# Score rows written and loaded by SyncE, projection weights in four other buffers, two first compares on ScalarE, output weights in four transfers

## The edit

- SyncE writes the score rows to `a_rows` and reads them back, both for head 0 and head 1; its instructions for this stand between the loads of the adjacency blocks 7, 8 and 11. Before, ScalarE issued the write and head 0's load, and SyncE loaded head 1's rows after the last projection.
- The four blocks of the projection weights lie in parts of `others`, `Nm` and `S8`, and no longer in `rows[1]`. The multiplication of the weights with a1 and a2 is one instruction per block.
- The last block of `S8` holds a weight block, so it isn't filled by VectorE: GpSimd sets it to zero after the last projection and adds both adjacency blocks to it by transfers. There are 34 pieces, 6 before head 2's weighted values; before, 32 and 4.
- ScalarE makes two of the 16 masks of head 0, VectorE 14. ScalarE's evictions of the front stand in another order.
- The output weights come in four transfers, each issued after the one before has landed.

```diff
...
 COMP = 2
-FRONT_PIECES = 4
+FRONT_PIECES = 6
+PIECES = 2 * NB + 2
 PER_HEAD = 2
+NACT0 = 2
 NACT1 = 14
...
         xT = seq[:, :, :, :].rearrange("p b h c -> p b (h c)")[:, :, 0:D].rearrange("p b (k i) -> p b k i", k=KB)
-        W = rows[:, 1, :].rearrange("p (k n) -> p k n", k=KB)
+        W = [others[:, 0, :].bitcast(fp32), others[:, 1, :].bitcast(fp32),
+             Nm[:, :, :].rearrange("p b c -> p (b c)")[:, 0:D], S8[:, NB - 1, :].bitcast(fp32)]
         wtmp = big[:, 32 * K:48 * K].bitcast(fp32).rearrange("p (s k n) -> p s k n", s=2, k=KB)
...
         s_half = sem("s_half")
+        s_zero = sem("s_zero")
         s_code = sem("s_code")
...
         def times_a(engine, s, done):
-            engine.tensor_tensor(wtmp[:, s, :, :].rearrange("p k (h d) -> p (k h) d", d=DH),
-                                 W.rearrange("p k (h d) -> p (k h) d", d=DH),
-                                 a12[:, s, :].unsqueeze(1).broadcast_to((P, KB * H, DH)),
-                                 ALU.mult).then_inc(done, 1)
+            for k in range(KB):
+                engine.tensor_tensor(wtmp[:, s, k, :].rearrange("p (h d) -> p h d", d=DH),
+                                     W[k].rearrange("p (h d) -> p h d", d=DH),
+                                     a12[:, s, :].unsqueeze(1).broadcast_to((P, H, DH)), ALU.mult).then_inc(done, 1)
         def bank_of(n):
...
             for k in range(KB):
-                sp.dma_start(W[:, k, :], w_seq[k * P:(k + 1) * P, :]).then_inc(w_in[k], 16)
+                sp.dma_start(W[k], w_seq[k * P:(k + 1) * P, :]).then_inc(w_in[k], 16)
             sp.dma_start(a12[:, 0, :], a1.rearrange("(o d) -> o d", o=1).broadcast_to((P, DH))).then_inc(a12_in, 16)
...
                 load_x(sp, q)
+
+            def first_rows(h):
+
+                for q in range(RQ):
+                    at = slice(q * (N // RQ), (q + 1) * (N // RQ))
+                    sp.dma_start(rows[:, h, at], a_dram[h:h + 1, at].broadcast_to((P, N // RQ))).then_inc(rows_in[h], 16)
+
             for b in range(NB):
...
                 sp.dma_start(stage[:, b % NST, :], near_v[b]).then_inc(adj_in[b % NST], 16)
-            sp.wait_ge(seq_mm, NB)
-            for q in range(RQ):
-                at = slice(q * (N // RQ), (q + 1) * (N // RQ))
-                sp.dma_start(rows[:, 1, at], a_dram[1:2, at].broadcast_to((P, N // RQ))).then_inc(rows_in[1], 16)
+                if b == 7:
+                    sp.wait_ge(abrow_ok, 1)
+                    for c in range(4):
+                        sp.dma_start(a_dram[:, c * CH:(c + 1) * CH], abrow[2 * H * c:2 * H * c + H, :])\
+                          .then_inc(arow_out, 16)
+                if b == 8:
+                    sp.wait_ge(arow_out, 64)
+                    first_rows(0)
+                if b == 11:
+                    first_rows(1)
             for h in range(H - 2):
...
             sp.wait_ge(group_done, NG * H)
-            sp.dma_start(WO, w_out.rearrange("(k p) n -> p k n", p=P)).then_inc(wo_in, 16)
+            for k in range(KB):
+                if k:
+                    sp.wait_ge(wo_in, 16 * k)
+                sp.dma_start(WO[:, k, :], w_out[k * P:(k + 1) * P, :]).then_inc(wo_in, 16)
+            sp.wait_ge(wo_in, 16 * KB)
             sp.dma_start(bias, b_out.rearrange("(o d) -> o d", o=1).broadcast_to((P, D))).then_inc(bias_in, 16)
...
             def piece(n):
-                b, c = n // 2, n % 2
+                last = n - 2 * (NB - 1)
+                b, c = min(n // 2, NB - 1), n % 2
+                side = near_v if last in (0, 1) else adj_v
                 at = slice(c * (N // 2), (c + 1) * (N // 2))
-                pool.wait_ge(s_half, b + 1)
+                if last < 0:
+                    pool.wait_ge(s_half, b + 1)
+                else:
+                    pool.wait_ge(s_zero, 1)
                 if n:
                     pool.wait_ge(s_both, 16 * n)
-                pool.dma_start(S8[:, b, at], adj_v[b][:, at], accum_op=ALU.add).then_inc(s_both, 16)
+                pool.dma_start(S8[:, b, at], side[b][:, at], accum_op=ALU.add).then_inc(s_both, 16)
             def weighted(h):
...
                 piece(n)
+            pool.wait_ge(seq_mm, NB)
+            pool.memset(S8[:, NB - 1, :].bitcast(fp32), 0.0).then_inc(s_zero, 1)
             for h in range(2, H):
...
             seq_out(1)
-            act.wait_ge(abrow_ok, 1)
-            for c in range(4):
-                act.dma_start(a_dram[:, c * CH:(c + 1) * CH], abrow[2 * H * c:2 * H * c + H, :]).then_inc(arow_out, 16)
-            for b in range(2, 7):
+            for b in range(2, 6):
                 seq_out(b)
-            act.wait_ge(arow_out, 64)
-            for q in range(RQ):
-                at = slice(q * (N // RQ), (q + 1) * (N // RQ))
-                act.dma_start(rows[:, 0, at], a_dram[0:1, at].broadcast_to((P, N // RQ))).then_inc(rows_in[0], 16)
             near(4)
+            seq_out(6)
             near(5)
...
             near(6)
+            seq_out(8)
             near(7)
-            seq_out(8)
             near(8)
...
             seq_out(14)
+            act.wait_ge(rows_in[0], 16 * RQ)
+            compare(1, 0, 0)
             seq_out(15)
+            compare(1, 1, 0)
             act.wait_ge(near_ok, NB)
...
             for s, product in ((1, wmul), (0, wmul1)):
-                dve.wait_ge(product, 1)
+                dve.wait_ge(product, KB)
                 dve.tensor_reduce(wab[:, :, s * H:(s + 1) * H],
...
             dve.wait_ge(rows_in[0], 16 * RQ)
-            whole_rows(0, NB)
+            whole_rows(NACT0, NB)
             half_sums(4, 12)
             last_values(0)
-            half_sums(12, NB)
-            dve.wait_ge(s_half, NB)
+            half_sums(12, NB - 1)
+            dve.wait_ge(s_half, NB - 1)
+            dve.wait_ge(near_ok, NB)
             filled(0)
...
             filled(3)
-            dve.wait_ge(dve_cmp, NB)
+            dve.wait_ge(act_masked, NACT0)
+            dve.wait_ge(dve_cmp, NB - NACT0)
             for c in range(NG):
...
             def acts_to(h):
-                return sum(acts_of(g) for g in range(h))
+                return NACT0 + sum(acts_of(g) for g in range(h))
             def cmps_to(h):
-                return NB + sum(NB - acts_of(g) for g in range(h))
+                return NB - NACT0 + sum(NB - acts_of(g) for g in range(h))
             def both_cuts(slot, h, s):
...
             divided(H - 2, H - 1)
-            dve.wait_ge(s_both, 16 * 2 * NB)
+            dve.wait_ge(s_both, 16 * PIECES)
             for b in range(NB):
...
                         pe.wait_ge(w_in[k], 16)
-                    last = pe.matmul(bank[:, :], xT[:, b, k, :], W[:, k, :], start=(k == 0), stop=(k == KB - 1))
+                    last = pe.matmul(bank[:, :], xT[:, b, k, :], W[k], start=(k == 0), stop=(k == KB - 1))
                 if k1 == KB:
...
                 turn_h(b, 0, EARLY)
-            pe.wait_ge(wo_in, 16)
+            pe.wait_ge(wo_in, 16 * KB)
             for b in range(2):
...
```

## The program it belongs to

```python
# layer 0: graph attention
seq = (x @ W_seq).reshape(N, H, DH)
score1 = einsum('nhd,d->hn', seq, a1)
score2 = einsum('nhd,d->hn', seq, a2)
scores = leaky_relu(score1[:, :, None] + score2[:, None, :], 0.2)
scores = scores + (1.0 - adj)[None] * -65500.0
attn = softmax(scores, axis=-1)
hidden = einsum('hij,jhd->ihd', attn, seq).reshape(N, D)
x = layernorm(x + elu(hidden @ W_out + b_out))
# layer 1: two products with adjacency matrices
a = (adj + adj.T) * 0.5 + eye(N)
dinv = a.sum(axis=1) ** -0.5
norm = dinv[:, None] * a * dinv[None, :]
out = layernorm(x + (adj @ norm) @ x)
```

## Where the time went without the edit

| what | value |
|---|---|
| median of three executions | 747.2 us |
| profiled execution, its own time | 746.21 us |
| profiled execution, span | 744.4 us |
| PE (TensorE matmul) busy | 724.1 us, 97% |
| DVE (VectorE) busy | 534.5 us, 72% |
| ACT (ScalarE) busy | 464.8 us, 62% |
| POOL (GpSimd) busy | 161.6 us, 22% |
| TensorE's granted clock, mean | 0.998 |
| PE in the chain that ended last | 88% |
| ACT in the chain that ended last | 6% |
| DMA in the chain that ended last | 3% |

### Its profile

How to read it: one execution, slowest core, us unless ns; L and a number is a source line. 1 busy time by engine, 2 the same in 40 slices (tenths; PEclk the granted TensorE clock), 3 DMA queues, 4 the chain that set the end, 5 groups by cost and what they waited for, 6 DMA issues and landing times.

```text
span 744.4 us, 23703 instructions
## 1 busy us (share of the span) xinstructions
PE 724.1 (97%) x10788; PEld 531.2 (71%) x10788; DVE 534.5 (72%) x763; ACT 464.8 (62%) x382; POOL 161.6 (22%) x189
## 2 busy tenths in 40 slices
PE   9988997999999999999999989999999999999997
PEld 4433797999999999999999986444444444444443
DVE  2259998899999999999999973899443223334434
ACT  0678399999999999999999902677331111000000
POOL 3039144221232221222221000455200000111101
PEclk9999999999999999999999999999999999999999
DMA  8976552333443333443333011222000000010111
GB/s 307 419 273 253 79 81 65 52 61 57 62 73 68 45 67 58 61 74 68 51 61 46 4 73 30 69 60 71 1 1 0 1 1 0 18 54 29 44 43 42
DMA packets 24786, 54.36 MB, mean 73 GB/s; under 512 B 2864, under 2 KB 7216, under 8 KB 22640
## 3 DMA queue, kind: packets, MB, share of 16 engines
q1 hardware_dynamic: 18288, 45.39, 17.9%
q0 software_dynamic: 4608, 4.20, 10.0%
q10 hardware_dynamic: 1792, 3.28, 1.3%
HBM read 61.11 MB, written 4.33 MB: 88 GB/s over the span
## 4 chain that ended last, share of the span: by engine, by line
PE 88%; ACT 6%; DMA 3%; issue 1%; DVE 0%; ACTq 0%; SPq 0%; POOL 0%; POOLq 0%; DVEq 0%
PE pb L1190 29%; PE pb L1133 20%; PE pb L1075 14%; PE pb L1160 7%; PE pb L989 4%; PE pb L1139 4%; PE pb L1141 4%; ACT big L430 3%; ACT adjT L420 2%; PE pb L1118 2%; PE pb L1136 2%; DMA rows<-a_rows 1%; DMA big<-in_adj_turned 1%; DMA a_rows<-big 1%; PE pb L1155 1%
## 5 line engine op out<-in xcount | busy, mean ns | idle before, releaser
L430 ACT ACTIVATE big<-rows,room 128x2048 int8<-128x2048 f32 x175 | 333.0, 2005 | 8.9 <-DMA rows<-a_rows 8.9
L1133 PE MATMUL pb<-room,big 128*128 128x132 f16 x2712 | 177.3, 221 | 0.0
L1133 PEld LDWEIGHTS pb<-room,big 128*128 128x128 fp8e4 x2712 | 161.3, 97 | 0.0
L627 DVE TENSOR_TENSOR big<-big,adjT 128x512 uint32<-128x512 uint32 (+1 forms) x200 | 150.9, 796 | 12.6 <-ACT big L430 12.4
L1075 PE MATMUL pb<-room,adjT 128*128 128x66 f16 x3616 | 119.0, 195 | 3.4 <-issue 3.4
L1075 PEld LDWEIGHTS pb<-room,adjT 128*128 128x128 fp8e4 x3616 | 116.9, 98 | 3.6 <-issue 3.6
L1190 PE MATMUL pb<-big,S 128*128 128x512 f16 x512 | 110.7, 379 | 0.0
L1190 PE MATMUL pb<-big,adjT 128*128 128x512 f16 x496 | 107.2, 379 | 0.0
L622 DVE TENSOR_SCALAR big<-rows,negb 128x2048 uint8<-128x2048 f32 x81 | 103.4, 1291 | 0.0
L1190 PEld LDWEIGHTS pb<-big,S 128*128 128x128 fp8e4 x512 | 50.1, 98 | 60.7 <-issue 0.6
L1190 PEld LDWEIGHTS pb<-big,adjT 128*128 128x128 fp8e4 x496 | 48.5, 98 | 58.5
(11 more groups left out here) (132 smaller groups left out, 747.0 us busy)
## 6 DMA issues: line engine op xcount, KB each, us to landing
big<-in_adj_turned SPq DMA_DIRECT2D x16, 1024.0 KB, 7.8
rows<-a_rows SPq DMA_DIRECT2D x60, 256.0 KB, 3.3
S<-in_adj POOLq DMA_DIRECT2D x32, 128.0 KB, 5.8
room<-in_x SPq DMA_DIRECT2D x16, 256.0 KB, 2.6
out<-room SPq DMA_DIRECT2D x15, 256.0 KB, 2.0
seq<-in_x_turned SPq DMA_DIRECT2D x2, 1024.0 KB, 13.5
rows<-in_L_gnn_W_seq SPq DMA_DIRECT2D x4, 256.0 KB, 4.6
seq<-in_x_turned ACTq DMA_DIRECT2D x1, 1024.0 KB, 13.0
```

The lines of the kernel that those rows point to most:

```text
L430: act.activation(masks[:, slot, t, :].bitcast(i8), rows[:, 1 - slot, :], ACT.Relu, bias=steepb[:, t, bass.ds(h, 1)], scale=STEEP).then_inc ...
L627: dve.tensor_tensor(m, m, adjT[:, t0:t1, :].bitcast(u32), ALU.bitwise_and).then_inc(masked, t1 - t0)
L1133: last = pe.matmul(bank[:, at:at + GC], mask.bitcast(fp8), vals[:, k, jb, 0:GC], start=False, stop=stop, skip_group_check=True)
```

## Forecast, written ahead of the run

TensorE, busy 283.83 of 285 us from 115 to 400 us, was taken to bound the heads, so gains come only ahead of them. 2.8 + 3.9 = 6.7 us gained gave a forecast of 740.6 us, range 737.5 to 744.5 us.

## On the chip

Change in run time: -0.62%.

The changed kernel takes 742.89 us (median of 9 executions, 740.09 to 743.68), the kernel before 746.73 us (median of 9). The ratio is 0.9938, 95% interval 0.9914 to 0.9961: 0.6% faster, 3.8 us by the medians. The profiled execution took 742.92 us, its span is 741.1 us against 744.4 us, so the two traces show 3.3 us of it. A ratio here is worked out from all executions of both kernels and is not the quotient of their medians; where the two differ, the interval says how much either is worth.

What follows compares the result with a forecast made beforehand.

Steps and rivals of the forecast that it cites:

- the two terms of the sum: TensorE's two delays ahead of the heads: 2.8 us from earlier adjacency blocks, 3.9 us from head 1's cut masks.
- The weights' four multiplications, the four output transfers and the zeroed block have slack and cost nothing: Side costs of the change, the output weights' transfers among them: all have slack and were put at no cost.
- The adjacency comes 2.8 us earlier: Front: with SyncE issuing, `near(4)` starts some 5 us earlier; transfers then limit, leaving 2.8 us for TensorE.
- VectorE's 2.6 us from two compares fewer: Front, head 0's masks: two of 16 compares that took 20.49 us leave VectorE, 2.6 us less, and they start earlier.
- The mask wait of 3.9 us goes: Head 1's masks: rows arrive early, ScalarE starts head 1 about 10 us earlier, so TensorE's 3.9 us wait goes.
- The counter-case: Two more 6 us pieces delay GpSimd's first weighted values past VectorE's need; with adjacency delayed too, 749 us; slower 0.05.
- rows in the block loads' queue: Front: score rows queued with the block loads delay the adjacency; together with late weighted values, 749 us; slower 0.05.

## Review

### Why the prediction was near in time and wrong in its reasons

I forecast 740.6 us (737.5 to 744.5) and a gain of 6.7 us; measured were 742.89 us and 3.8 us. That the time fell into the range is luck: the two terms of the sum did not come true as a gain, and a term put at nothing made up for much of them. (The sum is 0.1 us off besides: 747.2 less 6.7 is 740.5.)

The main cause of the gain is one that the forecast dismissed: the output weights in four transfers. In the kernel before, the single 1 MB transfer kept the DMA engines at a share of 0.85 for 4 us just when TensorE's next block of instructions was due. Such loads come 4 to 6 us apart there, and this one came 9 us after the last. TensorE stood still for 1.96 us in head 15. The last two groups of matmuls of that head start 1.79 to 1.80 us apart in each of six kernels with four transfers, and 3.94 and 3.89 us apart in the two with one: 2.1 us. The other 1.1 us of the 3.3 that the two traces differ by came ahead of that stretch, and is less than what traces of one and the same front differ by (3.6 us). With that part alone the kernel took 742.8 us against 745.2 us (ratio 0.9967, 0.9932 to 1.0003). With all of the change but that part it took 746.2 us against 745.1 us, no gain to be seen (0.9990, 0.9965 to 1.0015), while the same kernel with four transfers, measured beside it, took 742.7 us.

- "The weights' four multiplications, the four output transfers and the zeroed block have slack and cost nothing": nothing in the traces speaks against that as to cost, and still this is the step that failed, since it put the largest gain at nothing. I asked whether the four transfers come in time, not what the one transfer did to others. The row that could have told stood in the profile before: TensorE's "issue" wait of 3.4 us in 2 places, the longest 2.0 us.
- The adjacency comes 2.8 us earlier: wrong in sign in the profiled execution. ScalarE's idle of 5.33 us did go, and it turned to the fifth block 8.5 us earlier (33.97 instead of 42.45 us), but the last block was converted from 69.93 us instead of 68.24 us. Two other executions of the same front had it at 67.60 and 71.38 us, so at best it gained 0.6 us. I counted 10 MB at 429 GB/s right from the restart. In the profile the rate was only 229 to 305 GB/s in the six microseconds from 40 to 46 us. SyncE had stood at the wait for the written score rows (block 8 issued at 36.04 us, block 9 only at 41.64 us), and head 0's rows were on their way; how the dip splits between the two isn't shown. Then 1 MB of head 1's rows stood ahead of block 12. GpSimd's first accumulating transfer, issued at 59.58 us instead of 73.88 us, ran beside the last two blocks. With head 1's rows behind block 15 the kernel took 738.1 us against 745.2 us. That is 7.0 us, of which 2.1 us are the weights' transfers and 4.9 us are left for the front (6.6 and 4.5 us by the ratio). So even there the front was worth less than the 6.7 us that I gave it, and with the rows ahead of block 12 it was worth nothing that could be measured.
- VectorE's 2.6 us from two compares fewer were idle time: it waited 8.1 us for ScalarE's fill bits, which hang on the last adjacency block.
- The mask wait of 3.9 us goes: mostly, but that is less than it seems. ScalarE did start head 1's masks 8.9 us earlier (79.90 instead of 88.77 us), and the wait was 1.7 us, ended by VectorE as before. Yet with the front of the kernel before and only the output weights changed it was 0.8 us in the one trace taken, so the 3.9 us were in part one execution's. Left out of the sum was the clock: after the 3.9 us TensorE worked some 4 us at a granted clock of 0.60 and 0.55, worth 1.55 us. The changed kernel gave that back in the front, where 8.9 us of idle brought the clock to 0.50. With the rows loaded late but the rest of the change in place the wait was 3.9 us again and the time 742.2 us, no worse, because the front was then 4.9 us earlier.
- The counter-case, GpSimd's weighted values late, did not come about: they started at 101.76 us, and VectorE needed them at 116.9 us. Its other half, rows in the block loads' queue, did.

The Trainium skill, in "Runtime: NRT & Kernel Launch", section "Instruction fetch mechanics", says that each engine's instruction memory is refilled in blocks of 16 KiB by a DMA queue that the sequencer drives itself, while it executes. The trace agrees on the size: the instruction queue moved 1.38 MB in 84 packets, 16.4 KB each. The same section calls the cost of crossing a block mostly hidden; here the changed kernel's "issue" waits in the heads sum to 0.2 us, and in the kernel before the crossing cost 2.0 us where the weights' transfer was in the way.

Three things stay open. The medians of the kernels with the weights in four and in one, measured beside each other, differ by 3.5 us (742.74 and 746.20 us), their ratios by 1.9 us, and the traces show 2.1 us of cause; the intervals are wide enough to hold all three. The "issue" wait of 1.4 us in head 0 of the kernel before, which fell while head 1's rows and a piece were on the DMA engines, looks like the same thing. A copy with the same front had none there and one of 0.9 us 23 us later, when 8 us had passed between two loads of instructions, so the link to traffic is only argued. And how much of the front's 3 to 4 us of scatter between executions comes from GpSimd's accumulating transfer isn't known.

### What to carry to other kernels

Read TensorE's "issue" waits beside the DMA view of the same microseconds: a large transfer that is in nobody's way by the semaphores can still hold up an engine's instructions, and cutting it into four was free here, where its data was first read more than 10 us after the last part was there (452 us). A load moved early should not stand ahead of the transfers that bound the stage; right behind them it was worth 4 us. And price a wait of TensorE together with the slow stretch that the granted clock shows behind it.

### What the runs showed that I had not expected

- One transfer of 1 MB at a DMA share of 0.85 to 1.00 stopped TensorE for 2.0 and 1.9 us in two kernels; four of 256 KB, five times spaced and once not, did so in none of six.
- An accumulating transfer of 128 KB, issued by GpSimd, took 47% of the DMA engines' time for 0.06 MB, while the block loads beside it moved 0.46 MB in 2 us. The blocks then came 3.1 and 3.7 us apart instead of 2.5 and 2.7; in two other traces such a transfer was issued before the last block was there, at 60.08 and 63.42 us, and they came 2.5 us apart.
- TensorE idle for 3.9 us: then 0.60 and 0.55 of the clock for 4 us. Idle for 1.7 us in the changed kernel: 1.00 throughout, in the windows from 116 to 124 us. Idle for 2.1 us in the kernel before, ahead of its last row sums: 1.00 too.
- GpSimd's small value operations took 2.38 us beside VectorE's float compares and 0.54 to 0.56 us ahead of them. In the changed kernel they began at 41.56 us instead of 49.70 us, and half of them ran before the compares did. So GpSimd's first piece started 14.3 us earlier, while adjacency blocks were still being loaded.
